# Exponentials of group 1's Sinkhorn chain ahead of group 0's branch on ScalarE, and 19 in place of 17 iterations of chain 0 ahead of group 1

### What does this kernel compute?

```python
x_norm = x * rsqrt(mean(x * x) + eps)
H_res_logits = x_norm @ W_res.T + H_res_base          # 4 x 4 for each token
H_pre  = softmax(x_norm @ W_pre.T + H_pre_base)
H_post = softmax(x_norm @ W_post.T + H_post_base)
for _ in range(50):                                   # Sinkhorn, tau = 0.1
    u = -logsumexp(Z + v, axis=-1)
    v = -logsumexp(Z + u, axis=-2)
H_res = exp(Z + u + v)
H_res = (1 - g) * I + g * H_res
x_pre = einsum('btnc,btn->btc', x_streams, H_pre)
y = x_pre @ W_branch
out = einsum('btij,btjc->btic', H_res, x_streams) + y * H_post
```

### What does the change do?

On ScalarE `exps1(1)` is issued before `branch(0)` and no longer after it. On VectorE the constant that says how many iterations of chain 0 stand ahead of group 1's part (`rms1(1)`) goes from 17 to 19, which is 114 in place of 102 steps; the total of each chain stays 294 steps.

```diff
-SINK_AHEAD = 17
+SINK_AHEAD = 19
...
+            exps1(1)
             branch(0)
-            exps1(1)
             gather(1)
             for k in range(FOLD_SPLIT):
                 fold2(k)
```

### What did one profiled run look like?

One profiled execution on the slowest core, in us unless ns is written; L12 is line 12 of the kernel. 1 busy time (PEld: TensorE's weight loads), 2 busy tenths in 40 slices (PEclk: granted clock), 3 DMA queues, 4 the chain that ended last, 5 costly groups with the idle time before them and its releaser, 6 DMA issues. The chain is left out here.

```text
span 341.4 us, 4430 instructions
## 1 busy us (share of the span) xinstructions
PE 288.2 (84%) x1328; PEld 166.0 (49%) x1328; DVE 256.0 (75%) x1070; ACT 115.7 (34%) x265; POOL 51.3 (15%) x88
## 2 busy tenths in 40 slices
PE   1793999989988969996297999997869999988795
PEld 1351555544548527553297474343726444454452
DVE  1038700698854399999998888999999979779646
ACT  1010032244231572511460000003649747356600
POOL 8000000000000000000000000003645717291000
PEclk9997899659987999999598999999898999999999
DMA  5922920000000000000000000000000000174006
GB/s 176 280 68 84 413 82 0 0 2 1 1 0 0 3 0 0 3 0 1 0 1 2 0 0 4 0 0 0 0 1 2 1 0 0 28 234 112 3 0 246
DMA packets 7976, 14.91 MB, mean 44 GB/s; under 512 B 3096, under 2 KB 3240, under 8 KB 7568
## 3 DMA queue, kind: packets, MB, share of 16 engines
q1 hardware_dynamic: 6432, 11.84, 10.0%
q0 software_dynamic: 1232, 2.78, 3.1%
q10 hardware_dynamic: 288, 0.01, 0.0%
HBM read 9.38 MB, written 2.10 MB: 34 GB/s over the span
## 5 line engine op out<-in xcount | busy, mean ns | idle before, releaser
L1082 DVE RECIPROCAL sk_r<-sk_s 128x16 f32<-128x16 f32 x196 | 41.7, 237 | 2.1
L1078 DVE TENSOR_REDUCE sk_s<-Pm 128x16 f32<-128x64 f32 x196 | 41.5, 235 | 2.1
L1086 DVE TENSOR_TENSOR Pm<-Pm,sk_r 128x64 f32<-128x64 f32 x196 | 38.3, 220 | 2.2
L357 POOL TENSOR_SCALAR w_base<-c,d_inv 128x512 f32<-128x512 f32 x4 | 3.1, 770 | 224.3 <-DVE c L1173 224.3
L374 PE MATMUL bank<-w_ffn,w_base 128*128 128x512 f32 (+1 forms) x96 | 31.6, 488 | 2.7 <-ACT fold_base L752 2.7
L437 PE MATMUL bank<-w,X 128*128 128x512 f32 x64 | 30.5, 604 | 0.0
L573 PE MATMUL bank<-X,fold_base 128*128 128x512 f32 x64 | 28.9, 594 | 0.4 <-DVE lg L1158 0.4
L544 PE MATMUL bank<-fold_base,X 128*128 128x512 f32 x64 | 28.6, 594 | 0.4 <-DVE lg L1158 0.4
L1105 DVE SCALAR_TENSOR_TENSOR mixed<-c,H,mixed 128x128 f32<-128x128 f32 x96 | 26.3, 340 | 0.0
L374 PEld LDWEIGHTS bank<-w_ffn,w_base 128*128 128x128 f32 x96 | 15.8, 191 | 18.4 <-issue 14.8
L799 ACT ACTIVATE bank<-l,thr_up 128x512 f32<-128x512 f32 x28 | 18.8, 681 | 9.3 <-DVE l L1189 8.9
(11 more groups left out here) (215 smaller groups left out, 499.4 us busy)
## 6 DMA issues: line engine op xcount, KB each, us to landing
w_ffn<-in_w_ffn SPq DMA_DIRECT2D x1, 2304.0 KB, 11.4
X<-in_x SPq DMA_DIRECT2D x2, 1024.0 KB, 10.9
out_x<-c SPq DMA_DIRECT2D x8, 256.0 KB, 2.1
w<-in_w POOLq DMA_DIRECT2D x1, 1024.0 KB, 8.8
w_base<-in_w_base SPq DMA_DIRECT2D x1, 1024.0 KB, 4.8
mixed<-w_base SPq DMA_DIRECT2D x16, 64.0 KB, 2.7
mixed<-w_base POOLq DMA_DIRECT2D x16, 64.0 KB, 2.4
w_gate<-in_w_gate SPq DMA_DIRECT2D x2, 272.0 KB, 10.5
```

What stands on the lines that cost most here:

```text
L357: pool.tensor_scalar(level[v], X3[:, n % C, toks[n // C]], d_inv[:, v:v + 1], ROUND, ALU.mult, ALU.add).then_inc(pool_scaled, 1)
L1078: dve.tensor_reduce(sk_s[:, g], src, X_AXIS, ALU.add).then_inc(sk_step[g], 1)
L1082: dve.reciprocal(sk_r[:, g], sk_s[:, g]).then_inc(sk_step[g], 1)
L1086: dve.tensor_tensor(Pm[:, g], Pm[:, g], sk_r[:, g].unsqueeze(2 if by_col else 3).broadcast_to([P, T, NS, NS]), ALU.mult).then_inc(sk_step[ ...
```

### What were the times without the change?

| what | value |
|---|---|
| measured time, median of 3 | 343.38 us |
| profiled execution: its own time, its span | 343.17 us, 341.4 us |
| TensorE busy | 288.2 us (84%) |
| VectorE busy | 256.0 us (75%) |
| ScalarE busy | 115.7 us (34%) |
| longest wait of TensorE from 150 us on, for ScalarE's products of group 0 | 9.7 us |
| VectorE's wait for `sk_e` of group 1 | 9.5 us |

### What happened to the run time?

New time over old: 0.9737, so faster.

The kernel with the change takes 334.15 us (median of 4 runs, 332.44 to 334.95), against 343.89 us (4 runs, 342.39 to 346.74) for the kernel before, run beside it. The ratio is 0.9737, with a 95% interval of 0.9693 to 0.9781, which is 7.5 to 10.6 us less.

A forecast was written before the change was run, and what follows sets the result against it. From 116 to 214 us the latency of VectorE's Sinkhorn steps was taken as the limit; chain 1 starts about 9.4 us earlier, less about 0.2 us of new waits, so 343.4 - 9.2 = 334.2 us, range 332.2 to 337.0 us.

The forecast's parts named there:

- The close of group 1's chain: On VectorE, chain 1 closes earlier by the 9.4 us of its earlier start less about 0.2 us.
- A step costs 0.285 us with one chain or two: VectorE's Sinkhorn steps: three steps of both chains take 0.85 us, 0.285 us a step, whether one chain or two run.
- The 12 steps of chain 0: On VectorE, they fill 3.4 us of the 3.66 us wait for the last squares; chain 1 later gives 3.4 us back.
- The branch: ScalarE's branch of group 0 loses nothing: zx follows near 109.1 us, before the branch's bank at 109.79 us.
- ScalarE's products of group 0: They directly follow chain 0's close, 12.8 us earlier; having waited 7.99 us, they can come some 10 to 11 us earlier.
- about 0.2 us of new waits for TensorE: Taken off the 9.4 us of chain 1's earlier start before the gain reaches its close on VectorE.
- from the close of chain 1 the rest shifts whole: VectorE goes straight into group 1's mixing and the rest of the kernel moves whole, 343.4 - 9.2 = 334.2 us.
- The way it could have ended otherwise: TensorE's group 0 work in block 3 waits, its clock falls; some 4 us lost, 338 us; chance of within 2% 0.09.

### Why was the prediction right?

The forecast was 334.2 us, and 334.15 us was measured. The mechanism held, but that the sum agrees to a tenth of a microsecond is luck. The close of group 1's chain was forecast to come 9.2 us earlier and came 11.29 us earlier; 0.99 us of that was given back later, where nothing had been forecast; and the rest of the difference is no larger than the scatter between executions, of which the two profiled ones have 1.34 us.

**The main cause.** The kernel gains because VectorE's Sinkhorn chain of group 1 no longer waits 9.5 us for exponentials that ScalarE had queued behind the branch of group 0. From its start to its close the chain is one dependent step after another, and VectorE's program goes from the close straight into the mixing that the rest waits for. The distances here count from the second `ms`, the row in which VectorE reads the squares of group 1, since that row itself comes at a different time in each execution. Counted so, the chain's start came 9.58 us and its close 11.29 us earlier. With the exponentials moved alone, chain 1 closed 101.19 us after that point, against 101.06 us with the whole change and 112.35 us before, and the kernel took 335.95 us (four runs, 332.58 to 337.66). With the two iterations moved alone the kernel took 344.77 us, against 343.39 us for the kernel before run beside it (interval of the ratio 0.9974 to 1.0052), no gain. With the exponentials put into the middle of the branch, chain 1 started 2.49 us later and the kernel took 2.12 us more.

**A step costs 0.285 us with one chain or two.** The forecast took this from the trace before, and it held. These three rows of the kernel after, from the timeline of VectorE just ahead of the second close, show one chain alone:

```profile
203.07 0.27 DVE L1078 TENSOR_REDUCE sk_s<-Pm 128x16 f32<-128x64 f32 x1
203.37 0.25 DVE L1082 RECIPROCAL sk_r<-sk_s 128x16 f32<-128x16 f32 x1
203.65 0.22 DVE L1086 TENSOR_TENSOR Pm<-Pm,sk_r 128x64 f32<-128x64 f32 x1
```

From 203.07 us to the H at 203.91 us, which closes the chain, three steps of one chain take 0.84 us; before, three steps of both took 0.85 us (165.96 to 166.81 us). A step of the other chain in between is free there. The Trainium skill, in "VectorE: DVE Perf Modes", section "The TRN2 errata — SBUF-src ops pay a fixed extra latency per instruction", says that many small tiles pay a fixed cost each. These rows agree in that the size hardly shows: the reciprocal of 16 numbers a partition takes 0.25 us, the product of 64 takes 0.22 us.

**The 12 steps of chain 0.** They were forecast to take 3.4 us out of a 3.66 us wait and to be given back in full later. The wait fell to 0.37 us, a use of 3.29 us. The giving back shows in the stretch from group 0's first score in block 3 to the close of chain 1. The rows where it starts, before and after:

```profile
197.81 0.42 DVE L1157 TENSOR_TENSOR prod<-bank,keys 128x256 f32<-128x256 f32 x1 [0.37 <-ACT keys L778]
```

```profile
184.59 0.42 DVE L1157 TENSOR_TENSOR prod<-bank,keys 128x256 f32<-128x256 f32 x1 [0.29 <-ACT keys L778]
```

It lasts 16.05 us before (197.81 to 213.86 us) and 19.32 us after (184.59 to 203.91 us), 3.27 us more, and holds 54 steps of chain 1 before and 66 after, 12 more. So the increase from 17 to 19 iterations brings nothing that can be seen: with the exponentials moved, chain 1 closes 101.19, 101.06 and 100.99 us after the second `ms` with 17, 19 and 15 iterations, and the kernel with 15 takes 334.03 us.

**The branch.** ScalarE's branch of group 0 was forecast to lose nothing, and still waits 0.57 us for TensorE behind the last exponential. ScalarE's products of group 0 were forecast to come some 10 to 11 us earlier; they came 11.1 us earlier (65.62 us after the second `ms` before, 54.52 us after).

**The step that missed: about 0.2 us of new waits for TensorE.** The forecast took this off the 9.4 us by which chain 1 starts earlier. From the chain's start to its close there was no new wait of that kind; an old one went. VectorE had waited 1.49 us for the gate products of group 0 in block 3. They took 5.61 us before, at a mean granted clock of 0.70, and 3.94 us after, at 1.00 (TensorE's timeline, one row of each kernel):

```profile
182.64 5.61 PE L374 MATMUL bank<-w_gate,X 128*128 128x136 f32 x32 [2.21 <-issue]
```

```profile
171.07 3.94 PE L374 MATMUL bank<-w_gate,X 128*128 128x136 f32 x32 [1.95 <-issue]
```

From its start to its close the chain took 97.75 us before and 96.04 us after, 1.71 us less, and this wait is 1.49 us of it. So chain 1 closed 11.3 us earlier where 9.2 us had been forecast. This belongs to the moved exponentials: the wait of 1.49 us stands in the kernel with the two iterations alone, and is gone in the three others that have the exponentials earlier (with 17 iterations, with 15, and in the middle of the branch).

**The other step that missed: from the close of chain 1 the rest shifts whole.** From the close of chain 1 to the last addition it is 124.39 us before (213.86 to 338.25) and 125.38 us after (203.91 to 329.29), so 0.99 us was given back. From group 1's update in block 3 to the end, TensorE's granted clock was 1.00 before and 0.96 after. These are the stretches 293.77:341.40 of before and 284.29:332.50 of after (length; busy time of TensorE, its weight loads, VectorE, ScalarE, GpSimd; granted clock; DMA share; GB/s):

```profile
293.77:341.40 47.63, 39.22 (x390) 20.98 (x388) 33.54 (x77) 18.62 (x32) 12.11 (x24) 1.00 0.35 112
```

```profile
284.29:332.50 48.21, 40.90 (x390) 21.60 (x388) 33.64 (x77) 18.62 (x32) 12.11 (x24) 0.96 0.36 110
```

The same matmuls are busy 1.68 us longer. The other traces fall into the same two kinds. With the exponentials moved alone and with them in the middle of the branch, the clock of this stretch was 0.96 too, and from the close to the last addition it is 125.45 and 125.09 us. With the two iterations alone, and with the exponentials moved and 15 iterations, it was 1.00, and it is 124.40 and 124.46 us. What lowers the clock there was not found. With 11.29 us gained, 0.99 us given back and this execution 1.34 us late at `ms`, 8.96 us is left in the two profiled executions, 338.25 less 329.29 us.

**The way it could have ended otherwise** was forecast as TensorE running ahead, waiting and losing its clock, for 338 us. It did occur in small. TensorE waits 3.73 us for VectorE's scores, and the next eight matmuls take 5.40 us at a mean granted clock of 0.68; before, it waited 0.44 us, and they took 3.70 us at 1.00 (TensorE's timeline, before and after):

```profile
220.29 3.70 PE L573 MATMUL bank<-X,fold_base 128*128 128x512 f32 x8 [0.44 <-DVE lg L1158]
```

```profile
210.35 5.40 PE L573 MATMUL bank<-X,fold_base 128*128 128x512 f32 x8 [3.73 <-DVE lg L1158]
```

It costs next to nothing: VectorE's next stage starts 122.24 us after `ms`, against 122.18 us with the exponentials moved and 15 iterations, where there is neither. TensorE had slack there.

### What carries over to other kernels?

When a chain of small dependent steps sets the time, look at what its first step waits for: a few short instructions on a shared in-order engine can stand behind a block that itself waits. Moving them ahead was free here, as they ended before that block's own input was there. The largest idle time of the busiest engine is a poor guide: TensorE's 9.7 us wait could be brought down to 6.3 us for no gain, and be at 7.3 us in a kernel that has the whole gain.

### What did the runs show of the hardware?

The same 32 gate matmuls took 5.61 us at a mean granted clock of 0.70 before and with the iterations alone, and 3.9 to 4.0 us at 1.00, which is 2.4 GHz, in the four kernels with earlier exponentials; 0.70 is a mean over a stretch with both levels, 1.2 and 2.4 GHz. The length of TensorE's wait for products, some 12 to 14 us ahead, does not sort them: 9.7 and 6.3 us where they took 5.61 us, 1.6, 3.2, 3.7 and 7.3 us in the others. Nor does the gap just ahead: 2.2 us where they took 5.61 us, 1.2 to 2.5 us in the others. That the clock follows recent activity, as the Trainium skill says in "Trainium Architecture — The Big Picture", section "What this means for kernel authors", agrees with the block of eight at 5.4 us and a mean clock of 0.68 right behind a wait of 3.7 us, in all three kernels that have that wait. The clock is still full ahead of the gate products: in the kernel before it is 1.00 from 176 to 182.6 us, over the matmuls ahead of them and the gap, then 0.50 from 184 to 186 us, and 0.99 from 186 to 188 us. Why it falls behind this gap in two kernels and not in the other four is open.

Executions of these kernels reach the second `ms` between 101.5 and 106.1 us, a scatter half as large as the gain itself. The two latest, at 104.87 and 106.10 us, are the two with the lowest granted clock from 66 to 100 us, 0.79 and 0.77 against 0.82 to 0.85 in the others; what lowers it was not found. Distances from a fixed row told the variants apart where single medians could not.
